# Time recurrence of an RWKV layer: decay factors and numerator moved into two PSUM banks, slot turns and activation turns put together in the banks that stay

## What was changed

`fade = pt[1]` and `gain = pr` become home of the scans' factor and of a numerator. The ring of the pieces has six banks. `turn_slots` writes into the second half of `py`'s bank, and both halves of `turn_h` write into `pt[0]`, with waits that keep two engines from one bank. `scaled` writes into `fade`, so it comes after both scans: in the loop it moves from the end of the even tile to the odd tile, behind `tanh(s, 0)`. The DVE steps 7 to 10 change places: reciprocal, carry copy, then the three products in `fade`.

```diff
-        seven = pt + [py] + four
+        ring_banks = [pt[0], py] + four
+        fade, gain = pt[1][:, :], pr[:, :]
+        SCALED_AT = EXPS_AT[0] + 3
 # ACT
-                a.activation(b3, b3, ACT.Exp, scale=-1.0).then_inc(s_ex, 1)
-                a.activation(b1, b2, ACT.Exp, scale=-1.0, bias=hs[:, 1, c:c + 1]).then_inc(s_ex, 1)
+                a.activation(fade, b3, ACT.Exp, scale=-1.0).then_inc(s_ex, 1)
+                a.activation(gain, b2, ACT.Exp, scale=-1.0, bias=hs[:, 1, c:c + 1]).then_inc(s_ex, 1)
             def scaled(n, c):
-                a.wait_ge(s_wk, UNIT * n + 4)
-                a.wait_ge(s_ex, EXPS * n + 5)
-                a.activation(b2, opq[:, 3, 1:QT + 1], ACT.Copy, scale=cab[:, 1, c:c + 1]).then_inc(s_ex, 1)
+                a.wait_ge(s_wk, UNIT * n + 6)
+                a.activation(fade, opq[:, 3, 1:QT + 1], ACT.Copy, scale=cab[:, 1, c:c + 1]).then_inc(s_ex, 1)
-                a.activation(xs_t[:, par, :, :], pr[:, 0:KC * P]...
+                a.activation(xs_t[:, par, :, :], py[:, C:C + KC * P]...
             def tile(...):
                 tanh(s, 0)
+                if late:
+                    scaled(*late)
                 ...
                 half_t(s, 0)
-                if unit:
-                    scaled(*unit)
 # ACT, pieces: scaled(0, 0) moves from q = 13 to q = 16
                     exps(1, 1)
-                    scaled(1, 1)
             slot_tile_out(0, 0)
+            scaled(1, 1)
 # PE
             def turn_h(s, f, first_half=False):
                 t.wait_ge(s_h, 2 * s + f + 1)
+                if not first_half:
+                    t.wait_ge(s_ht, 2 * s + f)
-                    mm = t.transpose(pt[f][:, k * P:(k + 1) * P], ...
+                    mm = t.transpose(pt[0][:, k * P:(k + 1) * P], ...
             def turn_slots(s, py_free=None):
                 t.wait_ge(s_xs, 16 * (s + 1))
+                if py_free is not None:
+                    t.wait_ge(s_ye, py_free)
-                    mm = t.transpose(pr[:, k * P:(k + 1) * P], ...
+                    mm = t.transpose(py[:, C + k * P:C + (k + 1) * P], ...
             def down(s, after_turn=0):
                 t.wait_ge(s_ye, s)
+                t.wait_ge(s_xe, s + 2 + after_turn)
+            t.wait_ge(s_re, RP * ROUNDS)
             turn_slots(0)
-            t.wait_ge(s_re, RP * ROUNDS)
 # DVE
-                    lambda: scan(qs_new, up_old, b3, opq[:, 2, 0:1], ALU.add, ALU.mult),
-                    lambda: scan(ps_new, add_old, b3, opq[:, 1, 0:1], ALU.add, ALU.mult),
-                    lambda: stt(out=b1, in0=qs_new, scalar=ca, in1=b1, op0=ALU.mult, op1=ALU.add),
-                    lambda: stt(out=b2, in0=ps_new, scalar=ca, in1=b2, op0=ALU.mult, op1=ALU.add),
+                    lambda: scan(qs_new, up_old, fade, opq[:, 2, 0:1], ALU.add, ALU.mult),
+                    lambda: scan(ps_new, add_old, fade, opq[:, 1, 0:1], ALU.add, ALU.mult),
+                    lambda: stt(out=b1, in0=qs_new, scalar=ca, in1=gain, op0=ALU.mult, op1=ALU.add),
+                    lambda: v.reciprocal(b1, b1),
                     lambda: v.tensor_copy(carry...),
-                    lambda: v.reciprocal(b1, b1),
-                    lambda: stt(out=b2, in0=tt, scalar=1.0, in1=b2, op0=ALU.add, op1=ALU.mult),
-                    lambda: stt(out=tr[:, c, ds(j * QT, QT)], in0=b2, scalar=0.5, in1=b1, op0=ALU.mult, op1=ALU.mult),
+                    lambda: stt(out=fade, in0=ps_new, scalar=ca, in1=fade, op0=ALU.mult, op1=ALU.add),
+                    lambda: stt(out=fade, in0=tt, scalar=1.0, in1=fade, op0=ALU.add, op1=ALU.mult),
+                    lambda: stt(out=tr[:, c, ds(j * QT, QT)], in0=fade, scalar=0.5, in1=b1, op0=ALU.mult, op1=ALU.mult),
```

More of the change, by code:

```diff
@@ L585, in slot_tile_out @@
                 a.wait_ge(s_xt, s + 1)
-                a.activation(xs_t[:, par, :, :], pr[:, 0:KC * P].rearrange("p (k n) -> p k n", k=KC), ACT.Copy)\
+                a.activation(xs_t[:, par, :, :], py[:, C:C + KC * P].rearrange("p (k n) -> p k n", k=KC), ACT.Copy)\
                     .then_inc(s_xe, 1)
@@ L591, in half_t @@
                 a.wait_ge(s_tr, 2 * s + f + 1)
-                a.activation(h_t[:, 4 * f:4 * f + 4, :], pt[f][:, :].rearrange("p (k n) -> p k n", k=4), ACT.Copy)\
+                a.activation(h_t[:, 4 * f:4 * f + 4, :], pt[0][:, :].rearrange("p (k n) -> p k n", k=4), ACT.Copy)\
                     .then_inc(s_ht, 1)
@@ L604, in y_out, with tile @@
                 a.dma_start(slots_y[ds(s * P, P), :], y_sb[:, par, :]).then_inc(s_ys[par], 16)
-            def tile(s, par, unit=None, first_tile=False, stored=None):
+            def tile(s, par, unit=None, first_tile=False, stored=None, late=None):
                 tanh(s, 0)
+                if late:
+                    scaled(*late)
                 if not first_tile:
@@ L630, in _ @@
                     exps(0, 0)
+                if q == SCALED_AT:
                     a.wait_ge(s_cab, 1)
@@ L634, in _ @@
                     exps(1, 1)
-                    scaled(1, 1)
-                piece(q // RP, q % RP, seven[q % 7])
+                piece(q // RP, q % RP, ring_banks[q % 6])
             slot_tile_out(0, 0)
+            scaled(1, 1)
             def all_tiles(unit):
@@ L643, in all_tiles @@
                     for jj in range(ROUND_TILES):
-                        u = (it * 2 + (2 + jj // 2), jj // 2) if jj % 2 == 0 else None
-                        tile(it * ROUND_TILES + (LOOP + jj), (LOOP + jj) % 2, unit(u),
+                        u = (it * 2 + (2 + jj // 2), jj // 2)
+                        tile(it * ROUND_TILES + (LOOP + jj), (LOOP + jj) % 2,
+                             unit(u) if jj % 2 == 0 else None, late=unit(u) if jj % 2 else None,
                              stored=(it * 2 + (LOOP + jj - 1) // 2) * 16)
@@ L742, in pieces @@
                 for q in range(q0, q1):
[L743 to L747, removed]
+                    if q >= 6:
+                        t.wait_ge(s_re, q - 5)
+                    elif q >= 2:
+                        t.wait_ge(s_lc, q - 1)
+                    piece(q // RP, q % RP, ring_banks[q % 6])
             for n in range(NT // 2):
@@ L793, in gate_up, with turn_h, turn_slots, down @@
                 mm.then_inc(s_gu, 1)
-            def turn_h(s, f):
+            def turn_h(s, f, first_half=False):
                 t.wait_ge(s_h, 2 * s + f + 1)
+                if not first_half:
+                    t.wait_ge(s_ht, 2 * s + f)
                 for k in range(4):
                     q = 4 * f + k
-                    mm = t.transpose(pt[f][:, k * P:(k + 1) * P], h[:, q * P:(q + 1) * P], ident[:, :])
+                    mm = t.transpose(pt[0][:, k * P:(k + 1) * P], h[:, q * P:(q + 1) * P], ident[:, :])
                 mm.then_inc(s_tr, 1)
-            def turn_slots(s):
+            def turn_slots(s, py_free=None):
                 t.wait_ge(s_xs, 16 * (s + 1))
+                if py_free is not None:
+                    t.wait_ge(s_ye, py_free)
                 for k in range(KC):
-                    mm = t.transpose(pr[:, k * P:(k + 1) * P], xs[:, k * P:(k + 1) * P], ident[:, :])
+                    mm = t.transpose(py[:, C + k * P:C + (k + 1) * P], xs[:, k * P:(k + 1) * P], ident[:, :])
                 mm.then_inc(s_xt, 1)
-            def down(s):
+            def down(s, after_turn=0):
                 e = t.value_load(eid_i[0:1, ds(s, 1)], min_val=0, max_val=NE - 1)
@@ L815, in down, with tile @@
                 mm.then_inc(s_y, 1)
-            def tile(s, par, first_tile=False):
+            def tile(s, par, first_tile=False, py_free=None):
                 e = t.value_load(eid_i[0:1, ds(s, 1)], min_val=0, max_val=NE - 1)
@@ L825, in tile @@
                     turn_h(s - 1, 1)
-                turn_slots(s + 1)
+                turn_slots(s + 1, py_free)
                 if not first_tile:
@@ L832, in tile @@
                 else:
-                    down(s - 1)
-                turn_h(s, 0)
+                    down(s - 1, after_turn=1)
+                turn_h(s, 0, first_half=first_tile)
             t.wait_ge(s_pos, 1)
             t.wait_ge(s_cv, 1)
+            t.wait_ge(s_re, RP * ROUNDS)
             turn_slots(0)
-            t.wait_ge(s_re, RP * ROUNDS)
             tile(0, 0, first_tile=True)
@@ L843, in _ @@
                 for jj in range(ROUND_TILES):
-                    tile(it * ROUND_TILES + (LOOP + jj), (LOOP + jj) % 2)
+                    tile(it * ROUND_TILES + (LOOP + jj), (LOOP + jj) % 2, py_free=it * ROUND_TILES + (LOOP + jj - 1))
             for s in range(TAIL, MAYBE):
-                tile(s, s % 2)
+                tile(s, s % 2, py_free=s - 1)
             def finish(s):
@@ L853, in finish @@
                     skip_counts(t, [(s_xt, s + 2, m), (s_gu, 2 * s + 2, 2 * m), (s_tr, 2 * s + 2, 2 * m), (s_y, s + 1, m)])
-            rest(t, lambda s: tile(s, s % 2), finish)
+            rest(t, lambda s: tile(s, s % 2, py_free=s - 1), finish)
```

(2 more changed lines are left out.)

## What the kernel has to compute

```python
xn  = layernorm(x)
r, v, k = split(xn @ W_rvk.T)                    # layer 0, time mixing
# per channel, over time, with w = -exp(decay), u = first:
#   o' = max(w + o, k);  A = exp(w + o - o');  B = exp(k - o')
#   p' = A*p + B*v;      q' = A*q + B
#   y  = (a*p + b*v) / (a*q + b)                 # a, b: the same with u in place of w
x = x + (sigmoid(r) * y) @ W_out.T + moe(xn)     # moe: 4 experts, top 1, ff 1024, gated
xn = layernorm(x)
x = x + block_sparse_conv(xn) + ternary_dense(xn)   # layer 1
```

## Baseline

| what | us |
|---|---|
| median of 3 runs (lowest, highest) | 399.92 (397.96, 403.7) |
| profiled execution | 399.94 |
| its span, first to last instruction | 398.5 |
| PE busy | 356.5 |
| DVE busy | 270.6 |
| POOL busy | 222.6 |
| ACT busy | 138.9 |

### Profiler output for the unedited kernel

The page is one execution under the profiler, slowest core; times in us unless marked ns, Lnnn a source line. Parts: engine busy times, 40 slices in busy tenths (PEclk is TensorE's granted clock), DMA queues, the critical chain, the costliest instruction groups (busy, mean ns, idle before and its releaser), DMA issues.

```text
span 398.5 us, 6424 instructions
## 1 busy us (share of the span) xinstructions
PE 356.5 (89%) x1444; PEld 250.1 (63%) x1445; DVE 270.6 (68%) x418; ACT 138.9 (35%) x282; POOL 222.6 (56%) x180
## 2 busy tenths in 40 slices
PE   0699996368999999999999999999988959999996
PEld 0668885124666665565564565655677848888896
DVE  5874579793299999998999989821240888336134
ACT  2861371411252342522516233212221588000023
POOL 2000788886868888888888888867705720000000
PEclk9896999598999999999999999999999989999999
DMA  7999724899966557555668976598402310000015
GB/s 270 338 346 345 280 98 132 288 328 312 293 214 173 174 161 184 170 171 159 173 174 279 290 233 181 180 343 289 126 16 66 107 53 0 2 1 2 0 35 178
DMA packets 48118, 71.34 MB, mean 179 GB/s; under 512 B 4704, under 2 KB 28384, under 8 KB 48096
## 3 DMA queue, kind: packets, MB, share of 16 engines
q1 hardware_dynamic: 38352, 59.13, 46.9%
q10 hardware_dynamic: 8208, 7.74, 6.1%
q0 software_dynamic: 1536, 4.20, 3.2%
HBM read 56.76 MB, written 9.57 MB: 166 GB/s over the span
## 4 chain that ended last, share of the span: by engine, by line
PE 43%; DVE 31%; issue 10%; ACT 7%; DMA 4%; ACTq 2%; POOL 1%; DVEq 1%; POOLq 0%
PE py L813 7%; PE pg L790 6%; PE pu L790 5%; DVE big L1107 5%; PE pg L900 4%; PE pt L900 3%; PE pu L900 3%; DVE big L1098 3%; DVE big L1101 3%; DMA xs<-slots_x 2%; DVE th L1127 2%; DVE big L1099 2%; DVE big L1104 2%; DVE big L1100 2%; PE pr L900 2%
## 5 line engine op out<-in xcount | busy, mean ns | idle before, releaser
L493 POOL TENSOR_TENSOR acc<-acc,ring 128x512 f32 x128 | 186.7, 1458 | 39.0 <-POOL acc L493 28.5
L790 PE MATMUL pg<-big,xs_t 128*128 x144 | 72.0, 624 | 10.5 <-ACT xs_t L586 9.6
L790 PE MATMUL pu<-big,xs_t 128*128 x144 | 68.2, 597 | 0.0
L813 PE MATMUL py<-big,h_t 128*128 x288 | 65.6, 381 | 2.7 <-ACT h_t L592 2.6
L813 PEld LDWEIGHTS py<-big,h_t 128*128 128x128 f32 x288 | 54.3, 190 | 18.9 <-issue 12.4
L1127 DVE SCALAR_TENSOR_TENSOR th<-th,pu 128x512 f32<-128x512 f32 x36 | 24.3, 675 | 40.1 <-ACT th L597 39.9
L790 PEld LDWEIGHTS pu<-big,xs_t 128*128 128x128 f32 x144 | 28.0, 194 | 35.7 <-issue 35.7
L597 ACT ACTIVATE th<-pg 128x512 f32<-128x512 f32 x36 | 21.5, 597 | 78.2 <-PE pu L790 72.0
L790 PEld LDWEIGHTS pg<-big,xs_t 128*128 128x128 f32 x144 | 25.5, 198 | 30.5 <-issue 30.4
L481 POOL DMA_INDIRECT slots_x<-big,pos_i x16 | 17.1, 1068 | 27.0 <-DVE pos_i L1041 22.4
L799 PEld LDWEIGHTS pt<-ident,h 128*128 128x128 f32 x144 | 17.5, 141 | 17.9 <-issue 10.7
(11 more groups left out here) (279 smaller groups left out, 567.9 us busy)
## 6 DMA issues: line engine op xcount, KB each, us to landing
ring<-blocks SPq DMA_DIRECT2D x128, 256.0 KB, 3.0
acc<-h SPq DMA_DIRECT2D x1, 4608.0 KB, 20.2
big<-w_g SPq DMA_DIRECT2D x4, 1024.0 KB, 6.2
big<-w_u SPq DMA_DIRECT2D x4, 1024.0 KB, 6.1
big<-w_d SPq DMA_DIRECT2D x4, 1024.0 KB, 6.6
slots_x<-h SPq DMA_DIRECT2D x1, 2688.0 KB, 10.7
xs<-slots_x ACTq DMA_DIRECT2D x19, 128.0 KB, 3.5
slots_y<-y_sb ACTq DMA_DIRECT2D x18, 128.0 KB, 2.9
```

What stands on the lines that cost most here:

```text
L493: g.tensor_tensor(a, a, ring[:, place, :].rearrange("p (j o) -> p j o", j=TAPS), ALU.add)\
L790: mm = t.matmul(dst[:, :], xs_t[:, par, k, :], big[:, ds(e * per_e + (w_at + k * FF + 512 * f), 512)], start=(k == 0), stop=(k == KC - 1))
L813: mm = t.matmul(py[:, 0:C], h_t[:, k, :], big[:, ds(e * per_e + (down_at + k * C), C)], start=(k == 0), stop=(k == KF - 1))
```

## Timing with the edit

The kernel now needs 2.9% less time.

| us | before | after |
|---|---|---|
| median (lowest, highest; executions) | 401.58 (397.96, 403.7; 4) | 389.48 (387.62, 390.57; 4) |
| profiled execution | 399.94 | 389.95 |
| its span | 398.5 | 388.3 |

The ratio of the medians is 0.9705, interval 0.965 to 0.9759: faster by 3.0%. The forecast of 387.0 is 2.5 us too low, and its range, 384.5 to 391.5, held. The kernel before has four executions here and three in the forecast; its median was 399.92 there.

The account below looks back on a forecast made before the run. DVE was taken to bound the start and, from tile 8, the loop, whose floor is PE's. Tile 15 starting at 244.7 for 257.70 saves 13.0, tail nothing: 399.94 - 13.0 = 387.0 us, range 384.5 to 391.5.

Parts of the forecast that it names:

- Mechanism and prices: DVE instructions with two SBUF inputs wait for POOL's add, with one in PSUM not; scans 1.28 us, products 0.69.
- Start: Units 0 and 1 up to tile 2: first act_half 6.15 us sooner, tile 2 at 96.3 for 104.40, 8.1 saved.
- two gate and up pairs: PE at the start: 9.5 us for both, ending at 84.3, so the first turn starts at 84.4.
- Loop: Tiles 2 to 14: all 13 at PE's floor of 11.42 us; 4.8 us lost before.
- shared `pt[0]`: Even loop tiles: slack 0.86 us for turn_h's new wait; rival that it binds: 391 us, chance 0.09.
- Tail: From tile 15 on: down(14) waits 0.4 us longer, POOL keeps slack; effect on the time nothing.
- 9.58 us slot load: At tile 15, behind ACT's loads for layer 1: said to end later than down(14)'s added 0.4 us wait anyway.
- PSUM inputs at 0.1 more each: Rival, six DVE instructions a unit: 1.2 us more in units 0 and 1, total 387.9 us; chance 0.08.
- `fade` in place at 1.2, or at 2.1 and more: Rivals, two products a unit: at 1.2 us total 389, chance 0.09; from 2.1 gain gone, 408 at 2.6, chance 0.04.
- The waits beside POOL not being for the second SBUF input: Rival, DVE's units and start: they stay as they are, 400 us, up to 402 with new waits; chance 0.08.

Follow-up runs that it names:

- e1: The changed kernel with fade and gain in two SBUF tiles of their own, new order, waits and shared banks kept: 402.86 us, ratio 1.0019.
- e3: The kernel before, with POOL adding only 64 of each block's 512 columns and SP loading those alone: 383.45 us, one execution.
- e4: The changed kernel, with POOL adding only 64 of each block's 512 columns and SP loading those alone: 383.92 us, one execution.
- e5: The changed kernel again, unedited, on another chip: 390.53 us against 400.67 of the kernel before, ratio 0.9753.
- e7: The changed kernel with only the last half turn, turn_h(17, 1), moved to pt[1]: 387.13 us, ratio 0.968.
- e6: The changed kernel with ACT's four loads for layer 1 moved behind slot_tile_out in tile 15: 388.16 us, ratio 0.9695.
- e8: The changed kernel with layer 1's loads behind slot_tile_out and the last half turn in pt[1]: 386.03 us, ratio 0.9629.
- e9: The changed kernel with layer 1's loads later and the last half turn in pt[1], run again on a third chip: 386.29 us, ratio 0.9633.
- e2: The changed kernel with only fade moved to SBUF, gain left in PSUM: 404.27 us, one execution.

## Review

### Why the prediction was right, and the step that failed

**Mechanism and prices: right.** Scans were put at 1.28, products at 0.69. They measured 1.28 and 0.69 to 0.75, beside POOL's adds (by line, after), and e1, e3 and e4 show that it takes both POOL's adds and two inputs in SBUF. In detail the two products with a scalar per partition take 0.74 and 0.745, not 0.69: 0.05 more each, 0.2 over units 0 and 1.

**Start: 7.8 saved, forecast 8.1.** Counted from unit 0's first scan, the first `act_half` comes 6.2 us sooner (38.28 to 32.06), forecast 6.15. Less the 0.95 of shift, the first turn starts 0.3 sooner than forecast (83.11 for 84.4 - 0.95). From there to the gate product it is 1.00, the forecast had 0.44: behind a wait the transposes take 0.63, and 0.38 of idle time follows. Tile 1 then takes 11.52 for 11.42. Together that is the 0.3 that is missing. The forecast expected PE to come last there, and it was h: its 9.5 us for the two gate and up pairs are 9.7 by its own rows (76.14 to 83.95 + 1.88), but they took 9.2 after, and PE waited 0.69. The clock didn't fall behind that wait, as forecast.

**Loop: 4.9, forecast 4.8.** All 13 tiles at 11.42, no wait. The slack of the shared `pt[0]` was put at 0.86; it is 1.7. After, timeline of ACT in an even tile; PE's second turn starts at 133.31.

```profile
130.98 0.60 ACT L593 ACTIVATE h_t<-pt 128x512 f32<-128x512 f32 x1 [0.57 <-ACT y_sb L603]
...
134.01 0.69 ACT L580 ACTIVATE pt<-big,cab 128x512 f32<-128x512 f32 x1
```

The copy ends at 131.58. `scaled` follows without a wait, and takes 0.69, as forecast.

**Tail: "Nothing" was wrong.** This is the step that failed: the tail lost 3.7 us in the profiled execution and 0.6 in that of e5, the same program. The forecast said that `down(14)` waits 0.4 longer, and that the 9.58 us slot load covers it. That much was right: before, `down(14)` waited for `half_t`, now for the copy behind it, and in e5, where ACT's issues take as long as before, the wait is 1.13 for 0.71. Tiles 15 and 16 together take 24.23 us in e5 and 24.56 before, because tile 16, in which the slot load was late, takes 11.42 in place of 12.08. But this cover is worth 0.7 us, and the step never set it against what it had to cover. Three terms were missing:

- The issues on ACT ahead of that copy took 6.0 us in one execution and 7.5 in another. With the 0.4 the wait grew from 0.71 to 2.54: 1.8 us.
- The clock fell behind that wait, `down(14)` took 5.40 for 3.71: 1.7 us.
- The last tile has no other work between its two turns. The shared bank makes the second wait for the first's copy: 1.15, of which 0.9 stays (e7). The loop's slack was worked out, that of the last tile was not.

Together 4.4, less the 0.7 of the slot load that is no longer late: 3.7. In e5 it is 0.4 and 0.9 less 0.7: 0.6. The tail in the profiles that bear on it:

| | three issues on ACT | wait of `down(14)` | its time | tile 15 | tile 15 to end of last `down` | span |
|---|---|---|---|---|---|---|
| before | 6.0 | 0.71 | 3.71 | 12.48 | 41.5 | 398.5 |
| after | 7.5 | 2.54 | 5.40 | 15.91 | 45.2 | 388.3 |
| e5 (after) | 6.0 | 1.13 | 3.71 | 12.81 | 42.1 | 386.0 |
| e6 (loads later) | behind the copy | none | 3.62 | 11.42 | 40.7 | 383.2 |
| e7 (last bank) | 6.4 | 1.61 | 3.72 | 13.28 | 41.6 | 384.7 |
| e8 (both) | behind the copy | none | 3.62 | 11.41 | 39.8 | 384.7 |

Loads moved behind the copy can still cost something: in e9 the three issues take 8.0 us, PE waits 0.31 for an h in tile 16, and that tile takes 11.94.

In this stage e6's edit gives 1.4 us against e5's profile and 4.5 against that of after; e7's gives 0.9. The medians moved by 2.4 (e6), 3.4 (e7) and 4.5 (e8) from e5's 390.53. The interval of e8 lies below that of e5, those of e6 and e7 overlap it. So it is shown that the two edits together shorten the kernel; how much of the medians each gives is not. That the larger steps are the varying wait is not shown either, and the spreads don't bear it out: the six times of e6, where the wait is gone, spread over 5.7 us, like those of e5 (5.5); those of e7, where it is still there, over 3.4, those of e8 over 2.3. Why e7 alone gains 3.4, with 0.9 seen in its own profile, stays open.

**Part of the hit was luck.** The steps of the forecast give 13.0 less 0.3 (start), plus 0.1 (loop), less 3.7 (tail): 9.1 us. The profiled execution gained 10.2 of span, 1.1 of it in the first and the last line of the table of stages, which the change doesn't explain.

**The rivals.** PSUM inputs at 0.1 more each: no, scan 1.280 in PSUM against 1.284 in SBUF undisturbed. The Trainium skill, VectorE: DVE Perf Modes, section on the TRN2 errata, has 58 fixed cycles for SBUF sources and 120 for PSUM at 0.96 GHz; an estimate from it is 0.065 us more for PSUM. No such surcharge shows here: the last product takes 0.691 with a PSUM input (after) and 0.692 without (e3), and the measurement decides. `fade` in place at 1.2, or at 2.1 and more: no, 0.695 and 0.745. The shared `pt[0]`: not in the loop of after, but at the last tile it costs 0.9, and in e1, with DVE late, 0.5 in the even tile shown. The waits beside POOL not being for the second SBUF input: no, by e1 with e3.

### What to carry to other kernels

Where one line of a vector engine has two prices, line up its dear executions with what the neighbour engine does then, and move one input of the dear instructions to the other memory before anything is reordered: here 30 us of DVE time went, and 3% of the kernel. A loss that is put at nothing because a later wait covers it needs the size of the cover beside it: here the cover was 0.7 us, and `down(14)`'s wait with the slow `down` behind it cost 0.4 us more than before in one execution and 3.5 in another. And where buffers are put together, check the first and the last turn of the loop on their own; the slack of the middle doesn't hold there.

### What was not expected of the hardware

- DVE reads and writes one PSUM bank in the same instruction at almost no extra price: 0.695 for 128x512, against 0.691 with the result in SBUF.
- A copy of five elements waits for POOL too. After, by line:

```profile
L1113 DVE COPY carry<-big x8: 170/206/1286, 61.1 to 231.1; 128x5 f32 x6, 128x5 f32<-128x5 f32 x2
```

It has one input, takes 0.17 alone and up to 1.29 beside the adds; with the adds cut to an eighth (e4) its longest is 0.27. The reciprocal, with one input too, took 3.34 to 3.36 in all units of before and after.

- ACT's Exp takes 0.04 less into PSUM than into SBUF: 0.58 for 0.62, and 0.67 for 0.71 with a scalar per partition.
- POOL gains as well: its mean add went from 1458 to 1328 ns, and it waits 16.50 us for the last tile in place of 14.31.
- The clock fell behind the 2.54 us wait of after (0.64 in the stretch 255 to 259) and behind the 2.77 us wait of e2 (0.50 from 267 to 269), but not behind the waits of 0.69 (after), 1.13 (e5), 1.61 (e7) or 1.69 (e1).
